# The recurrent layer of a graph model on one core: the second half's transposition in two parts, and the first cell sum ahead of the second sum

## The chip, the cores and the metric

The kernel runs on one core of a Trainium2 chip. The metric is the device time of one execution, in microseconds (us); lower is better. Before the change, three runs took 6657.48, 6666.86 and 6675.07 us; the median is 6666.86 us.

## What is computed

The reference is a small model over 1250 nodes with 512 features each: a layer norm, graph attention and a mixing layer, then an LSTM that reads the 1250 nodes as one sequence (batch 1), a second layer norm, a graph convolution with linear attention, and two levels of experts. The change lies in the LSTM alone. Cut to what matters:

```python
def step(carry, x_t):
    h_prev, c_prev = carry
    combined = jnp.concatenate((x_t, h_prev), axis=1)
    f_t = jax.nn.sigmoid(combined @ W_f + b_f)
    i_t = jax.nn.sigmoid(combined @ W_i + b_i)
    c_tilde = jnp.tanh(combined @ W_c + b_c)
    c_t = f_t * c_prev + i_t * c_tilde
    o_t = jax.nn.sigmoid(combined @ W_o + b_o)
    h_t = o_t * jnp.tanh(c_t)
    return ((h_t, c_t), h_t)
```

Here x_t and h have 512 elements, so a step is a product of a vector of 512 with a matrix of 512 x 2048, and each step needs the h of the one before.

## The kernel before

The LSTM is the function `rows_and_lstm`, written as one program per engine; engines wait for each other on semaphores. The part of each gate that comes from x_t is computed ahead of time for chunks of 256 nodes, as row work that lies between the steps of the chunk before (102 steps of each chunk carry a piece of it). The 1250 steps themselves all do the same, written out where row work lies beside them and as a loop of two steps elsewhere.

The 512 elements of h stand as 4 columns of 128, and the work of a step is split into two **halves**, half 0 (columns 0 and 1) and half 1 (columns 2 and 3). The numbers 0 and 1 behind a name below are the half.

- **PE** (`rows`, L1607) multiplies h by the weights. A weight row is f16 in two terms (high and low), h too; one call of `rows` issues 16 products of 128 columns, each in one of four column strips of the array. A step (`step` on PE) waits for half 0 of h (`s_h[0]`), does three calls, waits for half 1 (`s_h[1]`), does two more and signals `s_gates[0]` (80 products in all), then three more and signals `s_gates[1]` (128 products). After these, `unread` issues products that nobody reads.
- **DVE** turns each half's 32 rows of sums in PSUM into columns (`to_columns`, the transposition, L1856: 128 partitions x 128 elements, 4 gates of 32), adds three terms per gate (`add_up`, the sum R, L1862), and, when ACT has taken the tanh, forms the products of the cell (`cell_terms`, called terms here, L1868), the output gate (`open_gate`, go, L1873), the new cell (`cell_sum`, L1879), and from its tanh the high f16 part of h (`high`, L1886), the full h (L1887) and the low part (`low`, L1892). `low` signals `s_h`.
- **ACT** takes the tanh of the gates of half 0 and of half 1 (L1732; a sigmoid is a tanh of half the argument), then the tanh of cell 0 and of cell 1 (L1737), lays the next step's input into the columns (L1720) and keeps h (L1742). Its order is that of its program:

```python
for q in range(2):
    act.wait_ge(s_sum[q], t + 1)
    act.activation(th[:, 2 * q:2 * q + 2, 1:], ..., ACT.Tanh, ...).then_inc(s_tanh[q], 1)
for q in range(2):
    act.wait_ge(s_cell[q], t + 1)
    act.activation(tc[:, 2 * q:2 * q + 2], th[:, 2 * q:2 * q + 2, 0], ACT.Tanh, ...)
```

What sets DVE's order is the function `step` of its program: the transposition and sum of half 0, the transposition of half 1, terms0, go0, the sum of half 1, cell sum 0, and then the rest.

Of the kernel before, what the change touches and what calls it, by code (L numbers as in the profile page):

```python
# [33 lines left out]
GATES = 4  # L34
# [1366 lines left out]
def on_dve(i):  # L1401
    return (WO <= i < LNF and i % 2 == 1 or i - LNF in (1, 2, *range(4, 12)) or i - LNL in (1, 2, *range(4, 12))
            or FF1 + 2 <= i <= FF2 and (i % 2 == 0 or i - FF1 in (3, 5, 7, 9)) or FF2 <= i < LNL and i % 2 == 1)
# [16 lines left out]
def rows_and_lstm(g, d, x, h, acc, wo_w2, w1, columns, late, spare_rows, spare_column, scale, h_scale):  # L1420
# [7 lines left out]
    with ExitStack() as s0:  # L1428
# [23 lines left out]
        turn = acc[:, 0:16 * 2 * SPREAD].rearrange("p (a q g e) -> p a q g e", a=2, q=2, g=GATES)  # L1452
# [7 lines left out]
        def scratch(c):  # L1460
# [4 lines left out]
        banks = [[s0.enter_context(nc.psum_tensor(f"l_bank{i}{q}", [P, 512], F32)) for q in range(2)]  # L1465
                 for i in range(2)]
# [4 lines left out]
        def pair(name):  # L1471
            return [sem(f"{name}{q}") for q in range(2)]

        s_gates, s_turned, s_sum, s_tanh, s_terms, s_open, s_cell, s_tcell, s_full, s_h = [
            pair(n) for n in ("gates", "turned", "sum", "tanh", "terms", "open", "cell", "tcell", "full", "h")]
# [301 lines left out]
        def _(dve):  # L1777
# [71 lines left out]
                                  denom[:, 0, r, :].unsqueeze(2).broadcast_to([P, H, D]),  # L1849
                                  ALU.mult).then_inc(s_divided, 1)  # L1850

            def to_columns(t, par, q):
                dve.wait_ge(s_gates[q], t + 1)
                if q == 0:
                    dve.wait_ge(s_input, t + 1)
                dve.transpose(turn[:, par, q, :, 1:33],  # L1856
                              banks[par][q][:, 0:128].rearrange("p (m r) -> p m r", r=32)).then_inc(s_turned[q], 1)

            def add_up(t, par, q):
                dve.wait_ge(s_turned[q], t + 1)  # L1860
                three = turn[:, par, q, :, :].rearrange("p g (v e) -> p v g e", e=SPREAD)[:, :, :, 0:3]
                dve.tensor_reduce(z[:, q, :].rearrange("p (v g) -> p v g", g=GATES), three, AX.X,  # L1862
                                  ALU.add).then_inc(s_sum[q], 1)

            def cell_terms(t, q):
                two = slice(2 * q, 2 * q + 2)
                dve.wait_ge(s_tanh[q], t + 1)
                dve.scalar_tensor_tensor(terms[:, two, :], th[:, two, 1:3], 1.0, th[:, two, 0:GATES + 1:GATES],  # L1868
                                         ALU.add, ALU.mult).then_inc(s_terms[q], 1)

            def open_gate(t, q):
                two = slice(2 * q, 2 * q + 2)
                dve.scalar_tensor_tensor(go[:, two], th[:, two, 3], 1.0, half_h[:, :], ALU.add,  # L1873
                                         ALU.mult).then_inc(s_open[q], 1)

            def cell_sum(t, q):
                two = slice(2 * q, 2 * q + 2)
                dve.wait_ge(s_terms[q], t + 1)
                dve.scalar_tensor_tensor(th[:, two, 0], terms[:, two, 0], 0.5, terms[:, two, 1], ALU.mult,  # L1879
                                         ALU.add).then_inc(s_cell[q], 1)  # L1880

            def high(t, par, q):
                two = slice(2 * q, 2 * q + 2)
                dve.wait_ge(s_tcell[q], t + 1)
                dve.wait_ge(s_open[q], t + 1)
                dve.tensor_tensor(hp[:, 1 - par, two, 30], go[:, two], tc[:, two], ALU.mult)  # L1886
                dve.tensor_tensor(full[:, par, two], go[:, two], tc[:, two], ALU.mult).then_inc(s_full[q], 1)  # L1887

            def low(t, par, q):
                two = slice(2 * q, 2 * q + 2)  # L1890
                dve.wait_ge(s_full[q], t + 1)
                dve.tensor_tensor(hp[:, 1 - par, two, 31], full[:, par, two], hp[:, 1 - par, two, 30],  # L1892
                                  ALU.subtract).then_inc(s_h[q], 1)

            def step(t, par, c=0, i=None):
                to_columns(t, par, 0)
                add_up(t, par, 0)
                to_columns(t, par, 1)
                cell_terms(t, 0)
                open_gate(t, 0)  # L1900
                add_up(t, par, 1)
                cell_sum(t, 0)
                cell_terms(t, 1)
                high(t, par, 0)
                cell_sum(t, 1)
                low(t, par, 0)
                open_gate(t, 1)
                high(t, par, 1)
                low(t, par, 1)
                if i is not None and on_dve(i):  # L1910
                    rows_step(c, i)
# [29 lines left out]
            for c in range(1, CHUNKS):  # L1941
                a = (c - 1) * W
                for t in range(a - 2 if a else 0, a):
                    step(t, t % 2)
                for i in range(STEPS):
                    step(a + i, i % 2, c, i)
                with dve.Fori(a + STEPS, a + W - 2, 2) as t:
                    step(t, 0)
                    step(t + 1, 1)
# [587 lines left out]
```

## Time and profile before

| | us |
|---|---|
| median of three runs | 6666.86 |
| lowest and highest | 6657.48, 6675.07 |
| the profiled execution | 6656.73 |
| its span, first to last instruction | 6655.0 |
| busy: PE, DVE, ACT in it | 5273.7, 3805.2, 1884.5 |
| first to last transposition of the recurrence | 1329.4 to 5677.0 |

The profile is of one execution. A duration in its rows runs from an instruction's start to the end of its writing, so that on DVE and ACT one instruction can start before the last one's end; from start to start one reads how fast an engine goes through its queue. The bracket behind a row in order of time is idle time of the engine before it, and what ended that.

### The profile page before, as it was taken

How to read it: one execution, taken by the hardware profiler on the slowest of the kernel's cores; microseconds unless marked ns; L12 is line 12 of the kernel's file. 1: busy time of each engine (PE TensorE's matmuls, PEld its weight loads, DVE VectorE, ACT ScalarE, POOL GpSimd, SP SyncE). 2: the span in 40 equal slices, each digit the busy share in tenths (PEclk: the TensorE clock that was granted, in tenths of full speed). 3: DMA queues.
4: the chain of work that ended last, by engine and by line, in shares of the span. 5: the costliest groups of instructions: out<-in, count | busy, mean ns of one | idle time of the engine just before them, and what ended most of it. 6: DMA issues, size and time to landing. Idle time of an engine off the chain costs nothing. (4 is left out here: it accounts for less than half of the span.)

```text
span 6655.0 us, 407364 instructions
## 1 busy us (share of the span) xinstructions
PE 5273.7 (79%) x179297; PEld 3622.4 (54%) x179297; DVE 3805.2 (57%) x22336; ACT 1884.5 (28%) x8915; POOL 678.1 (10%) x716
## 2 busy tenths in 40 slices
PE   1697947789877788777887778887777777887999
PEld 1243424566655666555665556665555555554545
DVE  6408757566666666665666666666666666574111
ACT  1112038433333333333333333333333333200000
POOL 0635435100000000000000000000000000251000
PEclk8799979999999999999999999999999999997999
DMA  2216455200000000000000000000000000221100
GB/s 77 85 51 156 123 141 160 90 24 29 9 0 0 10 30 23 0 0 7 27 29 0 0 0 20 29 12 0 0 0 0 0 0 0 79 80 51 67 32 16
DMA packets 172057, 242.24 MB, mean 36 GB/s; under 512 B 90361, under 2 KB 130937, under 8 KB 167826
## 3 DMA queue, kind: packets, MB, share of 16 engines
q0 software_dynamic: 41952, 116.33, 6.3%
q1 hardware_dynamic: 129714, 120.73, 5.8%
q8 instruction: 242, 3.96, 0.2%
q14 instruction: 149, 1.22, 0.1%
HBM read 224.38 MB, written 12.61 MB: 36 GB/s over the span
## 5 line engine op out<-in xcount | busy, mean ns | idle before, releaser
L1607 PE MATMUL l_bank<-l_w,l_hp 128*32 128x128 f16 x160000 | 2495.9, 220 | 817.6 <-DVE l_hp L1892 783.5
L1607 PEld LDWEIGHTS l_bank<-l_w,l_hp 128*32 128x32 f16 x160000 | 2257.9, 97 | 1430.8 <-DVE l_hp L1892 1372.2
L1856 DVE STREAM_TRANSPOSE agg<-l_bank 128x128 f32<-128x128 f32 x2500 | 792.5, 317 | 1196.2 <-PE l_bank L1607 1028.0
L1732 ACT ACTIVATE l_th<-l_z 128x8 f32<-128x8 f32 x2500 | 523.8, 210 | 2173.2 <-DVE l_z L1862 2173.2
L1617 PE MATMUL l_spare<-l_w 128*2 128x512 f16 x12312 | 889.3, 379 | 16.0 <-issue 15.9
L2078 POOL DMA_INDIRECT ga_rows<-r_table,dst_t x176 | 166.8, 948 | 4654.8 <-DMA r_table<-c_r 4528.9
L1737 ACT ACTIVATE l_tc<-l_th 128x2 f32<-128x2 f32 x2500 | 490.7, 196 | 466.3 <-DVE l_th L1879 466.3
L1868 DVE SCALAR_TENSOR_TENSOR l_terms<-l_th 128x4 f32<-128x4 f32 x2500 | 357.2, 143 | 256.9 <-ACT l_th L1732 256.9
L1886 DVE TENSOR_TENSOR l_hp<-l_go,l_tc 128x2 f16<-128x2 f32 x2500 | 422.0, 169 | 132.2 <-ACT l_tc L1737 1.4
L1862 DVE TENSOR_REDUCE l_z<-agg 128x8 f32<-128x24 f32 x2500 | 447.3, 179 | 42.6
L1892 DVE TENSOR_TENSOR l_hp<-l_full,l_hp 128x2 f16<-128x2 f32 x2500 | 422.3, 169 | 44.1 <-DVE l_full L1887 0.6
L1887 DVE TENSOR_TENSOR l_full<-l_go,l_tc 128x2 f32<-128x2 f32 x2500 | 385.8, 154 | 1.3 <-issue 1.3
L1879 DVE SCALAR_TENSOR_TENSOR l_th<-l_terms 128x2 f32<-128x2 f32 x2500 | 384.7, 154 | 1.1 <-issue 1.1
L1873 DVE SCALAR_TENSOR_TENSOR l_go<-l_th,l_half_h 128x2 f32<-128x2 f32 x2500 | 379.9, 152 | 0.1
L1742 ACT ACTIVATE xn<-l_full 128x4 f32 (+1 forms) x1250 | 261.6, 209 | 313.9 <-DVE l_full L1887 313.9
L1617 PEld LDWEIGHTS l_spare<-l_w 128*2 128x2 f16 x12312 | 260.6, 84 | 129.8 <-issue 21.6
L1289 PE MATMUL at_bank<-at_rows,at_onehot 128*128 128x512 f32 x352 | 203.8, 662 | 104.1 <-DVE at_rows L1262 59.2
L1720 ACT ACTIVATE agg<-l_xp 128x16 f32 (+1 forms) x1251 | 279.0, 223 | 0.2 <-issue 0.2
L2454 DVE TENSOR_TENSOR e_hid<-e_relu,e_chosen 128x1024 f32<-128x1024 f32 (+1 forms) x36 | 37.7, 1047 | 345.3 <-ACT e_relu L2442 345.3
L1550 PE MATMUL l_row_bank<-l_xp,w 128*128 128x256 f32 x704 | 197.4, 407 | 19.6 <-ACT l_xp L1699 10.3
L2408 PE MATMUL e_y<-e_hid,e_w 128*128 128x512 f32 (+1 forms) x576 | 212.4, 522 | 0.0
L2391 PE MATMUL e_h<-xn,e_w 128*128 128x512 f32 (+1 forms) x576 | 212.0, 521 | 0.0
(428 smaller groups left out, 4926.9 us busy)
## 6 DMA issues: line engine op xcount, KB each, us to landing
w<-in_g_W SPq DMA_DIRECT2D x128, 128.0 KB, 2.1
w<-in_l_Wx SPq DMA_DIRECT2D x128, 128.0 KB, 2.1
keys<-in_src_by_tile SPq DMA_DIRECT2D x7, 1344.0 KB, 6.6
e_w<-in_e_W SPq DMA_DIRECT2D x2, 4096.0 KB
e_chosen<-chosen SPq DMA_DIRECT2D x24, 256.0 KB, 6.0
wh<-in_l_Wh SPq DMA_DIRECT2D x1, 4096.0 KB, 17.5
late<-in_l_Wh SPq DMA_DIRECT2D x1, 4096.0 KB, 18.8
late<-in_l_Wx SPq DMA_DIRECT2D x1, 4096.0 KB, 12.5
```

The costliest lines, as they stand in the source:

```text
L1607: mm = pe.matmul(banks[par][q][32 * j:32 * j + 32, 0:128], hp[:, par, k, 30 - 30 * v:62 - 30 * v], w16[:, half, k, j, 256 * q + 128 * v:25 ...
L1617: pe.matmul(spare[32 * j:32 * j + 2, 0:512], w16[:, 0, k, j, 0:2], w16[:, 0, k, j, :], start=True, stop=True)
L1732: act.activation(th[:, 2 * q:2 * q + 2, 1:], z[:, q, :].rearrange("p (j m) -> p j m", m=GATES), ACT.Tanh, scale=2.0 ** -Z_BITS).then_inc(s ...
L1737: act.activation(tc[:, 2 * q:2 * q + 2], th[:, 2 * q:2 * q + 2, 0], ACT.Tanh, scale=0.5).then_inc(s_tcell[q], 1)
L1856: dve.transpose(turn[:, par, q, :, 1:33], banks[par][q][:, 0:128].rearrange("p (m r) -> p m r", r=32)).then_inc(s_turned[q], 1)
L1862: dve.tensor_reduce(z[:, q, :].rearrange("p (v g) -> p v g", g=GATES), three, AX.X, ALU.add).then_inc(s_sum[q], 1)
L1868: dve.scalar_tensor_tensor(terms[:, two, :], th[:, two, 1:3], 1.0, th[:, two, 0:GATES + 1:GATES], ALU.add, ALU.mult).then_inc(s_terms[q], 1)
L1873: dve.scalar_tensor_tensor(go[:, two], th[:, two, 3], 1.0, half_h[:, :], ALU.add, ALU.mult).then_inc(s_open[q], 1)
L1879: dve.scalar_tensor_tensor(th[:, two, 0], terms[:, two, 0], 0.5, terms[:, two, 1], ALU.mult, ALU.add).then_inc(s_cell[q], 1)
L1886: dve.tensor_tensor(hp[:, 1 - par, two, 30], go[:, two], tc[:, two], ALU.mult)
L1887: dve.tensor_tensor(full[:, par, two], go[:, two], tc[:, two], ALU.mult).then_inc(s_full[q], 1)
L1892: dve.tensor_tensor(hp[:, 1 - par, two, 31], full[:, par, two], hp[:, 1 - par, two, 30], ALU.subtract).then_inc(s_h[q], 1)
```

## The change

In `step` of DVE's program, the transposition of half 1 is issued as two instructions: the first takes gates 0 and 1 (64 of the 128 columns) and waits for `s_gates[1]`, the second takes gates 2 and 3 and signals `s_turned[1]`, for which the sum of half 1 waits. terms0 stands between them. Cell sum 0 stands ahead of the sum of half 1 and no longer behind it. The transposition of half 0 stays whole.

```diff
--- before.py
+++ after.py
@@ -1849,12 +1849,15 @@
                                   denom[:, 0, r, :].unsqueeze(2).broadcast_to([P, H, D]),
                                   ALU.mult).then_inc(s_divided, 1)
 
-            def to_columns(t, par, q):
-                dve.wait_ge(s_gates[q], t + 1)
+            def to_columns(t, par, q, gates=slice(0, GATES)):
+                if gates.start == 0:
+                    dve.wait_ge(s_gates[q], t + 1)
                 if q == 0:
                     dve.wait_ge(s_input, t + 1)
-                dve.transpose(turn[:, par, q, :, 1:33],
-                              banks[par][q][:, 0:128].rearrange("p (m r) -> p m r", r=32)).then_inc(s_turned[q], 1)
+                ins = dve.transpose(turn[:, par, q, gates, 1:33],
+                                    banks[par][q][:, 0:128].rearrange("p (m r) -> p m r", r=32)[:, gates, :])
+                if gates.stop == GATES:
+                    ins.then_inc(s_turned[q], 1)
 
             def add_up(t, par, q):
                 dve.wait_ge(s_turned[q], t + 1)
@@ -1895,11 +1898,12 @@
             def step(t, par, c=0, i=None):
                 to_columns(t, par, 0)
                 add_up(t, par, 0)
-                to_columns(t, par, 1)
+                to_columns(t, par, 1, slice(0, 2))
                 cell_terms(t, 0)
+                to_columns(t, par, 1, slice(2, GATES))
                 open_gate(t, 0)
+                cell_sum(t, 0)
                 add_up(t, par, 1)
-                cell_sum(t, 0)
                 cell_terms(t, 1)
                 high(t, par, 0)
                 cell_sum(t, 1)
```

On DVE, this is the order of one step before, from the transposition of half 0 on (L1856 the transpositions, L1862 the sums, L1868 terms, L1873 go0, L1879 cell sum 0, L1886 the high part of half 0):

```order
L1856 STREAM_TRANSPOSE agg<-l_bank 128x4x32
L1862 TENSOR_REDUCE l_z<-agg 128x8
L1856 STREAM_TRANSPOSE agg<-l_bank 128x4x32
L1868 SCALAR_TENSOR_TENSOR l_terms<-l_th 128x4
L1873 SCALAR_TENSOR_TENSOR l_go<-l_th,l_half_h 128x2
L1862 TENSOR_REDUCE l_z<-agg 128x8
L1879 SCALAR_TENSOR_TENSOR l_th<-l_terms 128x2
L1868 SCALAR_TENSOR_TENSOR l_terms<-l_th 128x4
L1886 TENSOR_TENSOR l_hp<-l_go,l_tc 128x2
```

And this is the same stretch of DVE's order in the changed program, where three lines have been added above, so that L1857 is the transposition, L1865 the sum, L1871 terms, L1876 go, L1882 the cell sum, L1889 the high part:

```order
L1857 STREAM_TRANSPOSE agg<-l_bank 128x4x32
L1865 TENSOR_REDUCE l_z<-agg 128x8
L1857 STREAM_TRANSPOSE agg<-l_bank 128x2x32
L1871 SCALAR_TENSOR_TENSOR l_terms<-l_th 128x4
L1857 STREAM_TRANSPOSE agg<-l_bank 128x2x32
L1876 SCALAR_TENSOR_TENSOR l_go<-l_th,l_half_h 128x2
L1882 SCALAR_TENSOR_TENSOR l_th<-l_terms 128x2
L1865 TENSOR_REDUCE l_z<-agg 128x8
L1871 SCALAR_TENSOR_TENSOR l_terms<-l_th 128x4
L1889 TENSOR_TENSOR l_hp<-l_go,l_tc 128x2
```

The transposition of half 1 has become two of half the width around terms0, and go0 and cell sum 0 stand between its second part and the sum of half 1. From terms1 on, nothing has moved. Each step has one DVE instruction more.

On ACT, one step reads so in the changed program, as before (L1720 the input, L1732 the tanh of the gates of both halves, L1737 the tanh of both cells, L1742 the kept h):

```order
L1720 ACTIVATE agg<-l_xp 128x2x2x4
L1732 ACTIVATE l_th<-l_z 128x2x4 x2
L1737 ACTIVATE l_tc<-l_th 128x2 x2
L1720 ACTIVATE agg<-l_xp 128x2x2x4
L1742 ACTIVATE xn<-l_full 128x4
```

Here and on PE nothing has moved; the tanh of cell 0 stands behind the gate tanh of both halves.

## Rows read from the trace of the kernel before

**Rows 1.** The page: span, and busy time of each engine with share and instructions.

```profile
span 6655.0 us, 407364 instructions
PE 5273.7 (79%) x179297; PEld 3622.4 (54%) x179297; DVE 3805.2 (57%) x22336; ACT 1884.5 (28%) x8915; POOL 678.1 (10%) x716
```

**Rows 2.** The page, costliest groups: calls, busy, mean ns, idle before and releaser.

```profile
L1607 PE MATMUL l_bank<-l_w,l_hp 128*32 128x128 f16 x160000 | 2495.9, 220 | 817.6 <-DVE l_hp L1892 783.5
...
L1856 DVE STREAM_TRANSPOSE agg<-l_bank 128x128 f32<-128x128 f32 x2500 | 792.5, 317 | 1196.2 <-PE l_bank L1607 1028.0
...
L1887 DVE TENSOR_TENSOR l_full<-l_go,l_tc 128x2 f32<-128x2 f32 x2500 | 385.8, 154 | 1.3 <-issue 1.3
```

**Rows 3.** Line L1856, the transpositions: ns min/median/max, first and last start.

```profile
L1856 DVE STREAM_TRANSPOSE agg<-l_bank x2500: 316/317/319, 1329.4 to 5677.0; 128x128 f32<-128x128 f32 x193
```

**Rows 4.** Waits in the recurrence, 1325 to 5682 us: total, times, longest us.

```profile
PE l_bank L1607 <- DVE l_hp L1892: 783.5, 1224, 1.2
ACT l_tc L1737 <- DVE l_th L1879: 466.3, 1250, 0.7
```

**Rows 5.** Instructions in order of time, 3505.0 to 3508.6: start us, us, instruction.

```profile
3505.10 1.97 PE L1607 MATMUL l_bank<-l_w,l_hp 128*32 128x128 f16 x128 [0.80 <-DVE l_hp L1892]
...
3505.48 0.17 DVE L1892 TENSOR_TENSOR l_hp<-l_full,l_hp 128x2 f16<-128x2 f32 x1
...
3506.45 0.32 DVE L1856 STREAM_TRANSPOSE agg<-l_bank 128x128 f32<-128x128 f32 x1 [0.80 <-PE l_bank L1607]
3506.80 0.18 DVE L1862 TENSOR_REDUCE l_z<-agg 128x8 f32<-128x24 f32 x1
...
3507.02 0.21 ACT L1732 ACTIVATE l_th<-l_z 128x8 f32<-128x8 f32 x1 [1.25 <-DVE l_z L1862]
3507.12 0.32 DVE L1856 STREAM_TRANSPOSE agg<-l_bank 128x128 f32<-128x128 f32 x1
3507.36 0.12 DVE L1868 SCALAR_TENSOR_TENSOR l_terms<-l_th 128x4 f32<-128x4 f32 x1
3507.41 0.15 DVE L1873 SCALAR_TENSOR_TENSOR l_go<-l_th,l_half_h 128x2 f32<-128x2 f32 x1
3507.47 0.18 DVE L1862 TENSOR_REDUCE l_z<-agg 128x8 f32<-128x24 f32 x1
3507.57 0.15 DVE L1879 SCALAR_TENSOR_TENSOR l_th<-l_terms 128x2 f32<-128x2 f32 x1
3507.69 0.21 ACT L1732 ACTIVATE l_th<-l_z 128x8 f32<-128x8 f32 x1 [0.46 <-DVE l_z L1862]
3507.80 0.19 ACT L1737 ACTIVATE l_tc<-l_th 128x2 f32<-128x2 f32 x1
3507.93 0.17 DVE L1868 SCALAR_TENSOR_TENSOR l_terms<-l_th 128x4 f32<-128x4 f32 x1 [0.21 <-ACT l_th L1732]
3508.02 0.17 DVE L1886 TENSOR_TENSOR l_hp<-l_go,l_tc 128x2 f16<-128x2 f32 x1
3508.10 0.15 DVE L1887 TENSOR_TENSOR l_full<-l_go,l_tc 128x2 f32<-128x2 f32 x1
3508.17 0.15 DVE L1879 SCALAR_TENSOR_TENSOR l_th<-l_terms 128x2 f32<-128x2 f32 x1
3508.29 0.17 DVE L1892 TENSOR_TENSOR l_hp<-l_full,l_hp 128x2 f16<-128x2 f32 x1
3508.36 0.20 ACT L1737 ACTIVATE l_tc<-l_th 128x2 f32<-128x2 f32 x1 [0.37 <-DVE l_th L1879]
...
3508.51 0.29 PE L1607 MATMUL l_bank<-l_w,l_hp 128*32 128x128 f16 x8 [0.80 <-DVE l_hp L1892]
```

**Rows 6.** Groups by shape, 1400 to 5700 us: two lengths of one operation.

```profile
L1810 DVE TENSOR_TENSOR edge<-edge 128x256 f32<-128x256 f32 x23 | 9.7, 423 | 0.5
...
L1794 DVE TENSOR_TENSOR xn<-x,l_stat 128x512 f32<-128x512 f32 x8 | 5.5, 683 | 0.0
```

**Rows 7.** Windows, a quiet stretch: busy time by engine, PEclk the granted clock.

```profile
3500.00:4000.00 500.00, 383.12 (x20477) 290.55 (x20468) 306.57 (x2348) 155.54 (x881) 0.00 (x0) 1.00 0.00 0
```

## The prediction

> **What bounds the kernel now.** I read the page first: of a span of 6655.0 us no engine is busy throughout, PE has 79% and DVE 57% [rows 1], and the costliest lines, L1607, L1856 and the small ones after them, have 2500 calls or 64 times as many: they are the 1250 steps of the recurrence, two halves each [rows 2]. The first and the last transposition lie 4348 us apart [rows 3], so two thirds of the kernel are one chain of steps. The waits say who closes the loop of a step: in 1224 of 1250 steps PE's first product waits for DVE's l_hp (783.5 us in all) [rows 4]. PE is not the limit; it waits for DVE, which waits for PE.
>
> One quiet step in order of time shows the loop [rows 5]. All in us after 3500, names as in the code, 0 and 1 for the halves: products start at 5.10 and run 1.97, to 7.07. The transposition of half 0 starts at 6.45, its sum at 6.80, its tanh at 7.02. The transposition of half 1 starts at 7.12, 0.05 after PE's last product: R0 (the sum of half 0) had left DVE free near 6.90, so PE sets this start. Then terms0 7.36, go0 7.41, the sum of half 1 (R1) 7.47, cell sum 0 7.57; on ACT tanh1 7.69 and behind it the tanh of cell 0 at 7.80; on DVE terms1 7.93, the high part of h0 8.02, full 8.10, the low part 8.29, and PE's next product at 8.51. So one turn is 2.02 (first product to the transposition of half 1) + 0.35 (to R1) + 0.22 (to tanh1) + 0.11 (to the tanh of cell 0) + 0.22 (to the high part) + 0.27 (to the low part) + 0.22 (to PE) = 3.41 us.
>
> Two things matter. R1 starts 0.35 after its transposition, and R0 too starts 0.35 after its own (6.45 to 6.80) with nothing between them on DVE: R1 is held by its transposition being finished, not by terms0 and go0. And the tanh of cell 0, which belongs to the first half, stands behind tanh1 in ACT's order; cell sum 0 starts at 7.57, and from the other half (cell sum 1 at 8.17, its tanh at 8.36) one needs 0.19 to the tanh, so it could have gone at 7.76. It went 0.11 after tanh1. The loop closes through the **second** half's sum.
>
> **The change, part by part.** Nothing on PE or ACT is moved; on DVE one instruction more per step and another order.
>
> *Transposition in two parts.* Before: 0.24 from its start to the next instruction (7.12 to 7.36), 0.35 to the sum that needs it. tanh0 ends at 7.23, so terms0 was ready some 0.1 earlier and the 0.24 is the transposition's own. No row shows 64 columns. Streaming rows give a slope: TENSOR_TENSOR of 512 and 256 elements took 683 and 423 ns [rows 6], 1.02 ns per element, so 64 columns fewer save 65 ns: the half then takes 317 - 65 = 252 ns, 0.17 to the next instruction and 0.28 until its sum may start. Cheap end: cost in proportion to the columns (0.12 and 0.18). Dear end: a half costs what the whole does (0.24 and 0.35). I take the slope, because it comes from one operation at two lengths on the same engine; against the cheap end stands a two-element operation that still takes 154 ns [rows 2], as much as that end would give 64 columns (158).
>
> One page speaks against splitting. The Trainium skill ("VectorE: DVE Perf Modes", section "The TRN2 errata") puts a VectorE instruction reading PSUM at 120 cycles plus one per element at 0.96 GHz, and says that many small tiles pay the latency each. By it, as an estimate, the whole is 258 ns and a half 192, the split costs 125 ns a step, 0.125 x 1224 = 153 us, and the time would be 6810 us. The trace has 317 ns for the whole, not 258; no run here shows the half yet.
>
> *terms0 between the parts.* With the transposition of half 1 started at 0 (PE sets it as before): terms0 at 0.17 (its tanh is ready at 7.23 + 0.03, that is 0.14), the second part 0.04 behind it (terms0 to go0: 7.36 to 7.41), at 0.21.
>
> *go0 and cell sum 0 ahead of R1.* go0 follows the second part at 0.21 + 0.17 = 0.38, cell sum 0 at 0.42, and R1 is free to leave the queue at 0.42 + 0.07 (full to cell sum 1, 8.10 to 8.17) = 0.49. Its operand is finished at 0.21 + 0.28 = 0.49 too. So the cell sum costs nothing as long as the second part covers it; without that cover it would cost its 0.07. Its wait for terms0, new at this place, is met: terms0 began at 0.17 and takes up to 0.17. Behind it on DVE stand R1 and, through R1, tanh1, so a wait there would go straight into the loop.
>
> *The sum.* R1 starts 0.49 to 0.50 after the transposition's start instead of 0.35: **+0.15 us a step**, where the two rounded sums leave 0.14 to 0.15. Everything behind R1 hangs on tanh1 and moves with it: terms1 (0.24 after tanh1 begins) and the tanh of cell 0 (0.11) both lead to the high part at 0.33. What the change gains, terms0 0.07 earlier and cell sum 0 at 0.42 instead of 0.45, ends at the tanh of cell 0, which is late by R1's delay. The second half stays hidden: its l_hp is done 0.55 after PE's start (5.65), and PE needs it after 48 of 128 products, 0.74.
>
> 0.15 x 1224 steps in which PE waits for DVE = 184 us; the other 26 steps may hide it, up to 4 us. Against the profiled execution, 6656.7 us (span 6655.0): **6841 us**. That execution lies 10 us under the median of the three runs (6666.9), inside their spread of 18 us; a measurement can tell about 0.3%, 20 us.
>
> **Rivals.**
> 1. *A half is as dear as the whole.* Second part at 0.24 + 0.04 = 0.28, R1 at 0.63: +0.28 x 1224 = 343 us, **7000 us**. For it: most of the cost of short operations is fixed (154 ns for two elements). Against: elements do cost time in [rows 6].
> 2. *A half costs half.* terms0 then waits for its tanh, 0.14; second part at 0.18; go0 0.30, cell sum 0.34, R1 at 0.41 by the queue: +0.06 x 1224 = 73 us, **6730 us**. Even so it is slower: no split can start R1 before the second part is done, and that part begins 0.18 late.
> 3. *The other side: the loop closes through the first half.* PE starts on half 0 alone, and a half 1 that is 0.15 late would still be hidden (0.74 - 0.55 = 0.19). If the tanh of cell 0 were released by its own cell sum, it would start at 0.42 + 0.19 = 0.61 instead of 0.68 after the transposition: -0.07 x 1224 = -86 us, **6571 us**. For it: the waits name l_th, the cell sum, as the only releaser of that line [rows 4]. Against: in the step the 0.37 so labelled stands before the second cell tanh only, and the first comes 0.11 behind tanh1. It decides at one point: whether the tanh of cell 0 can start before tanh1 does. ACT's order, which the change leaves alone, says no, and on DVE terms1 stands ahead of the high part as well.
> 4. *The clock falls*, since PE's idle time before the products (0.80) grows by 0.15. In quiet stretches the granted clock is 1.00, the 2.4 GHz level, with that gap in every step [rows 7]. At 1.2 GHz the 1.97 us of products would double: +1.97 x 1224 = 2411 us, about 9070 us.
>
> That the change does not do what it says is out: in the order of the changed program every step has two half-width transpositions with terms0 between them.
>
> **How the numbers follow.** Forecast 0.82; rival 1 0.07; rival 2 0.06; rival 3 0.04; rival 4 0.01. The time is the forecast's. The range goes down to rival 2, 6730, and up to a half that is midway between the slope and the dear end, +0.215 x 1224 = 263 us, 6920; rivals 1, 3 and 4 (0.12) stay outside. Slower by over 0.3%: all but rival 3, 0.96. Rival 3 is faster, 0.03, with 0.01 of it for a gain that PE's own pace eats, within 0.3%.
>
> **What would show it.** In the changed profile: 2500 transpositions of 64 columns near 0.25 us beside 1250 of 0.317; a step of 3.56 us; R1 0.49 to 0.50 after the first half-width part; the tanh of cell 0 still 0.11 behind tanh1; PE's wait for l_hp near 0.95. If the step grows but R1's distance does not, the loop is not the one that I read; if a half takes 0.3 us, rival 1; if the tanh of cell 0 starts ahead of tanh1, rival 3; if products slow down, rival 4.

## The result and the profile after

The changed kernel took 6820.75 us (median of 8 runs, 6818.39 to 6826.73); the kernel before, beside it, 6667.26 us (8 runs, 6657.48 to 6675.07). The ratio is 1.0232, 95% interval 1.0221 to 1.0243: **slower** by 153.5 us, inside the range 6730 to 6920 and 20 us under the forecast of 6841.

One quiet step of the changed kernel in order of time (start us, us, instruction; compare [rows 5]):

```profile
3700.02 1.97 PE L1607 MATMUL l_bank<-l_w,l_hp 128*32 128x128 f16 x128 [0.94 <-DVE l_hp L1895]
...
3701.37 0.32 DVE L1857 STREAM_TRANSPOSE agg<-l_bank 128x128 f32<-128x128 f32 x1 [0.80 <-PE l_bank L1607]
3701.72 0.18 DVE L1865 TENSOR_REDUCE l_z<-agg 128x8 f32<-128x24 f32 x1
3701.94 0.21 ACT L1732 ACTIVATE l_th<-l_z 128x8 f32<-128x8 f32 x1 [1.25 <-DVE l_z L1865]
3702.04 0.25 DVE L1857 STREAM_TRANSPOSE agg<-l_bank 128x64 f32<-128x64 f32 x1
3702.22 0.13 DVE L1871 SCALAR_TENSOR_TENSOR l_terms<-l_th 128x4 f32<-128x4 f32 x1
3702.26 0.24 DVE L1857 STREAM_TRANSPOSE agg<-l_bank 128x64 f32<-128x64 f32 x1
3702.42 0.12 DVE L1876 SCALAR_TENSOR_TENSOR l_go<-l_th,l_half_h 128x2 f32<-128x2 f32 x1
3702.46 0.15 DVE L1882 SCALAR_TENSOR_TENSOR l_th<-l_terms 128x2 f32<-128x2 f32 x1
3702.53 0.18 DVE L1865 TENSOR_REDUCE l_z<-agg 128x8 f32<-128x24 f32 x1
3702.75 0.21 ACT L1732 ACTIVATE l_th<-l_z 128x8 f32<-128x8 f32 x1 [0.60 <-DVE l_z L1865]
3702.86 0.19 ACT L1737 ACTIVATE l_tc<-l_th 128x2 f32<-128x2 f32 x1
...
3703.57 1.97 PE L1607 MATMUL l_bank<-l_w,l_hp 128*32 128x128 f16 x128 [0.94 <-DVE l_hp L1895]
```

Read it from the first half-width part at 2.04 (us after 3700). terms0 is at 0.18 and the second part at 0.22; R1 (the sum of half 1) follows at 0.49, where it stood at 0.35. tanh1 comes 0.22 behind R1, and the tanh of cell 0 0.11 behind tanh1, both as before. The rest of the loop has kept its lengths: 2.02 from PE's first product to the transposition of half 1, and 1.04 from R1 to PE. The turn is 3.55 instead of 3.41, and PE's bracket has grown from 0.80 to 0.94.

The waits of the recurrence say the same for all steps ([rows 4] had 783.5 us in 1224 waits, 0.64 each; here it is 0.78 each):

```profile
PE l_bank L1607 <- DVE l_hp L1895: 962.6, 1233, 1.2
```

And the groups by shape (count, busy us, mean ns) price the parts: 247 ns for 64 columns beside 317 for 128.

```profile
L1857 DVE STREAM_TRANSPOSE agg<-l_bank 128x64 f32<-128x64 f32 x2500 | 575.3, 247 | 204.3 <-PE l_bank L1607 35.8
L1857 DVE STREAM_TRANSPOSE agg<-l_bank 128x128 f32<-128x128 f32 x1250 | 396.6, 317 | 979.3 <-PE l_bank L1607 977.8
```

### The profile page after: what moved, and what is told of

Same layout as the page of the kernel before. It is cut to its first block and busy times, and to the rows that moved or that the text cites. A ratio compares the mean times of both kernels' runs of the same rounds, so it can differ in the third digit from the quotient of the medians.

```text
span 6821.5 us, 408614 instructions
## 1 busy us (share of the span) xinstructions
PE 5265.6 (77%) x179297; PEld 3619.4 (53%) x179297; DVE 3898.2 (57%) x23586; ACT 1884.1 (28%) x8915; POOL 681.0 (10%) x716
## 5 line engine op out<-in xcount | busy, mean ns | idle before, releaser
L1607 PE MATMUL l_bank<-l_w,l_hp 128*32 128x128 f16 x160000 | 2486.9, 220 | 992.8 <-DVE l_hp L1895 962.6
L1857 DVE STREAM_TRANSPOSE agg<-l_bank 128x64 f32<-128x64 f32 (+1 forms) x3750 | 971.9, 270 | 1183.6 <-PE l_bank L1607 1013.7
L1732 ACT ACTIVATE l_th<-l_z 128x8 f32<-128x8 f32 x2500 | 523.3, 209 | 2340.7 <-DVE l_z L1865 2340.7
L1737 ACT ACTIVATE l_tc<-l_th 128x2 f32<-128x2 f32 x2500 | 490.4, 196 | 467.9 <-DVE l_th L1882 467.9
L1871 DVE SCALAR_TENSOR_TENSOR l_terms<-l_th 128x4 f32<-128x4 f32 x2500 | 363.5, 145 | 343.5 <-ACT l_th L1732 343.5
L1889 DVE TENSOR_TENSOR l_hp<-l_go,l_tc 128x2 f16<-128x2 f32 x2500 | 423.1, 169 | 131.0 <-issue 0.5
L1865 DVE TENSOR_REDUCE l_z<-agg 128x8 f32<-128x24 f32 x2500 | 446.5, 179 | 42.6
L1882 DVE SCALAR_TENSOR_TENSOR l_th<-l_terms 128x2 f32<-128x2 f32 x2500 | 384.3, 154 | 0.6 <-issue 0.6
L1742 ACT ACTIVATE xn<-l_full 128x4 f32 (+1 forms) x1250 | 261.6, 209 | 312.0 <-DVE l_full L1890 312.0
L1876 DVE SCALAR_TENSOR_TENSOR l_go<-l_th,l_half_h 128x2 f32<-128x2 f32 x2500 | 339.9, 136 | 0.1
L1720 ACT ACTIVATE agg<-l_xp 128x16 f32 (+1 forms) x1251 | 279.0, 223 | 0.2 <-issue 0.2
```

The source lines that it names most:

```text
L1607: mm = pe.matmul(banks[par][q][32 * j:32 * j + 32, 0:128], hp[:, par, k, 30 - 30 * v:62 - 30 * v], w16[:, half, k, j, 256 * q + 128 * v:25 ...
L1732: act.activation(th[:, 2 * q:2 * q + 2, 1:], z[:, q, :].rearrange("p (j m) -> p j m", m=GATES), ACT.Tanh, scale=2.0 ** -Z_BITS).then_inc(s ...
L1857: ins = dve.transpose(turn[:, par, q, gates, 1:33], banks[par][q][:, 0:128].rearrange("p (m r) -> p m r", r=32)[:, gates, :])
```

## The experiments

The runs were taken at two times, each beside its own runs of the kernel before. That took 6682.95 us beside four of the experiments: split only, order only, the parts back to back, and the first kernel of the section on the first half. It took 6676.61 us beside the others. So each experiment is told as a difference to the kernel before of its own time; the change itself is +153.5 us. Times within a step count from the start of half 1's transposition, or of its first part.

### Split only: cell sum 0 back behind the sum of half 1

```diff
                 open_gate(t, 0)
-                cell_sum(t, 0)
                 add_up(t, par, 1)
+                cell_sum(t, 0)
```

> The split and terms0 between its parts are kept; cell sum 0 goes back behind the sum of half 1 (R1). My theory: R1 is held by the second part being finished, 0.21 + 0.28 = 0.49 us after the first part's start, with or without the cell sum ahead of it; cell sum 0 then starts near 0.59, its tanh could go at 0.78, and tanh1 + 0.11 = 0.82 still holds it. So the time of the changed kernel, 6821 us, within 12 us, and a step of 3.56 us. Rival: the moved cell sum is what costs (0.07 us a step ahead of R1); then about 86 us less, 6735 us. Rival: the cell sum's earlier place is worth something; then slower than 6821 us.

6830.86 us, ratio 1.0226 (1.0209 to 1.0244), +148 us: the change's own cost, within the intervals of both. The step shows why the cell sum was free. R1 stands at 0.49 after the first part in both, and here nothing stands on DVE between go0 at 0.38 and R1. What R1 waits for is the end of the second part, at 0.46 (0.22 + 0.24); it starts 0.03 behind it:

```profile
3701.75 0.25 DVE L1857 STREAM_TRANSPOSE agg<-l_bank 128x64 f32<-128x64 f32 x1
3701.92 0.13 DVE L1871 SCALAR_TENSOR_TENSOR l_terms<-l_th 128x4 f32<-128x4 f32 x1
3701.97 0.24 DVE L1857 STREAM_TRANSPOSE agg<-l_bank 128x64 f32<-128x64 f32 x1
3702.13 0.12 DVE L1876 SCALAR_TENSOR_TENSOR l_go<-l_th,l_half_h 128x2 f32<-128x2 f32 x1
3702.24 0.18 DVE L1865 TENSOR_REDUCE l_z<-agg 128x8 f32<-128x24 f32 x1
```

### Order only: a whole transposition, cell sum 0 ahead of the sum of half 1

```diff
                 open_gate(t, 0)
+                cell_sum(t, 0)
                 add_up(t, par, 1)
-                cell_sum(t, 0)
```

> The kernel before with a whole transposition, and only cell sum 0 ahead of R1. My theory: terms0 starts 0.24 after the transposition, its result serves the cell sum 0.19 later, at 0.43, and R1 stands behind that wait and starts at 0.50 instead of 0.35: 0.15 x 1230 steps = 185 us, about 6850 us. So the order alone, without the split to cover it, would cost as much as the whole change. Rival: the order costs nothing and the split everything; then 6667 us. Rival: the cell sum costs only its own 0.07 ahead of R1; then about 6750 us.

6806.39 us, ratio 1.0187 (1.017 to 1.0204), +123 us. Without the second part to cover it, the cell sum does cost, but the number was off: I had put its wait for terms0 at 0.19 from start to start. The trace has 0.15:

```profile
3702.96 0.32 DVE L1856 STREAM_TRANSPOSE agg<-l_bank 128x128 f32<-128x128 f32 x1
3703.20 0.12 DVE L1868 SCALAR_TENSOR_TENSOR l_terms<-l_th 128x4 f32<-128x4 f32 x1
3703.24 0.15 DVE L1873 SCALAR_TENSOR_TENSOR l_go<-l_th,l_half_h 128x2 f32<-128x2 f32 x1
3703.35 0.16 DVE L1879 SCALAR_TENSOR_TENSOR l_th<-l_terms 128x2 f32<-128x2 f32 x1
3703.43 0.17 DVE L1862 TENSOR_REDUCE l_z<-agg 128x8 f32<-128x24 f32 x1
```

R1 is at 0.47 instead of 0.35, so 0.12 a step; the prediction had put a cell sum without cover at 0.07. Either edit alone is a loss, and their losses do not add: in the change the cell sum runs while the second part drains.

### Two parts back to back, terms0 behind both

```diff
                 to_columns(t, par, 1, slice(0, 2))
-                cell_terms(t, 0)
                 to_columns(t, par, 1, slice(2, GATES))
+                cell_terms(t, 0)
                 open_gate(t, 0)
-                cell_sum(t, 0)
                 add_up(t, par, 1)
+                cell_sum(t, 0)
```

> The transposition in two parts of 64 columns, one right behind the other; terms0, go0, R1 and cell sum 0 behind them in the order of before. It prices the split by itself. My theory: second part at 0.17, R1 at 0.17 + 0.28 = 0.45 instead of 0.35: 0.10 x 1230 = 123 us, about 6790 us, a step of 3.51 us; the remaining 0.04 of the change is terms0 between the parts. Rival: the fixed share that the Trainium skill's page on VectorE gives, 0.125 us, about 6820 us, so that terms0 between the parts would cost nothing. Rival: terms0's place is the whole cost; then 6667 us.

6752.57 us, ratio 1.0103 (1.0086 to 1.012), +70 us, little more than half of what I expected. In the rows two transpositions on end are merged into one line:

```profile
3703.46 0.38 DVE L1857 STREAM_TRANSPOSE agg<-l_bank 128x64 f32<-128x64 f32 x2
3703.77 0.12 DVE L1871 SCALAR_TENSOR_TENSOR l_terms<-l_th 128x4 f32<-128x4 f32 x1
3703.81 0.15 DVE L1876 SCALAR_TENSOR_TENSOR l_go<-l_th,l_half_h 128x2 f32<-128x2 f32 x1
3703.88 0.18 DVE L1865 TENSOR_REDUCE l_z<-agg 128x8 f32<-128x24 f32 x1
```

The groups by shape of this run put the mean of a part lower than in the change, where it is 247 ns:

```profile
L1857 DVE STREAM_TRANSPOSE agg<-l_bank 128x64 f32<-128x64 f32 x2500 | 475.0, 228 | 211.9 <-PE l_bank L1607 43.7
```

By itself in the trace, the first part takes 0.25, as in the change, and the second 0.21. The second is recorded at 0.17, where I expected it, but ends at 0.38, some 0.04 sooner than a part of 0.25 would have. R1 follows that end, at 0.42, 0.07 late. The split by itself is thus about half of the change's 0.14; the other half is terms0 between the parts. An estimate of 0.125 us for one further instruction that reads PSUM, by the fixed 120 cycles at 0.96 GHz of the Trainium skill ("VectorE: DVE Perf Modes", section "The TRN2 errata"), is not what a split costs here: the trace shows 0.07, since the second part begins 0.17 behind the first, while that still runs until 0.25. That the prediction's estimate from this figure, 6810 us, lies closer to the measured time than the forecast is luck: 0.07 for the split and as much for terms0 happen to add up to nearly the same.

### terms0 and go0 between the parts

```diff
                 cell_terms(t, 0)
-                to_columns(t, par, 1, slice(2, GATES))
                 open_gate(t, 0)
+                to_columns(t, par, 1, slice(2, GATES))
                 cell_sum(t, 0)
```

> The changed kernel with go0 between the two parts too, behind terms0. My theory: each small operation between the parts puts the second part off by the 0.04 that lies between terms0 and the next instruction, and the first one costs 0.04 more since the second part can follow the first directly at 0.14 but terms0 only at 0.17: second part at 0.26, R1 at 0.26 + 0.28 = 0.54, 0.19 over the kernel before per step, about 225 us over it. Rival: only the turn from transposition to another kind of operation costs; then as the change, about 150 us over it.

6916.01 us, ratio 1.0356 (1.0339 to 1.0373), +239 us. The second part is 0.29 behind the first instead of 0.22, so go0 adds 0.07, not the 0.04 that I took from [rows 5]; R1 is at 0.56:

```profile
3700.38 0.25 DVE L1857 STREAM_TRANSPOSE agg<-l_bank 128x64 f32<-128x64 f32 x1
3700.55 0.12 DVE L1871 SCALAR_TENSOR_TENSOR l_terms<-l_th 128x4 f32<-128x4 f32 x1
3700.60 0.15 DVE L1876 SCALAR_TENSOR_TENSOR l_go<-l_th,l_half_h 128x2 f32<-128x2 f32 x1
3700.67 0.24 DVE L1857 STREAM_TRANSPOSE agg<-l_bank 128x64 f32<-128x64 f32 x1
...
3700.94 0.18 DVE L1865 TENSOR_REDUCE l_z<-agg 128x8 f32<-128x24 f32 x1
```

With the run before, one reading fits all three kernels. A 64-column part holds DVE's queue for 0.14 and a small operation for 0.07 to 0.08, and the start recorded for whatever stands right behind a transposition is late by some 0.03 to 0.04. Back to back the second part then starts at 0.14, recorded as 0.17; with terms0 between at 0.14 + 0.08 = 0.22; with both at 0.14 + 0.08 + 0.07 = 0.29. A record that starts late should be short by as much, and it is: 0.21 for the second part back to back (0.24 to 0.25 elsewhere), 0.12 for a small operation right behind a part (0.15 to 0.16 elsewhere). So 0.17 and 0.04 were never two prices; only their sum was. That such a start is late, rather than the work shorter, is a reading that no run shows by itself.

### The cut after one gate: 32 and 96 columns

```diff
-                to_columns(t, par, 1, slice(0, 2))
+                to_columns(t, par, 1, slice(0, 1))
                 cell_terms(t, 0)
-                to_columns(t, par, 1, slice(2, GATES))
+                to_columns(t, par, 1, slice(1, GATES))
```

> The changed kernel with the cut after one gate: parts of 32 and 96 columns instead of 64 and 64. My theory: a part costs a fixed share plus 1.02 ns per column, so the place of the cut does not matter: terms0 at 0.14 (0.174 less 32 ns, and its tanh is ready then), second part at 0.18, finished 0.31 later, R1 at 0.49 as with two equal parts; 150 us over the kernel before, within 12 us. Rival: narrow parts are no cheaper than 64 columns; then R1 at 0.52 and about 210 us over it. Rival: cost in proportion to columns; then R1 at 0.45 and about 120 us over it.

6870.59 us, ratio 1.0287 (1.0269 to 1.0304), +194 us: 41 us more than with two equal parts, which I had said would be equal.

```profile
3703.00 0.22 DVE L1857 STREAM_TRANSPOSE agg<-l_bank 128x32 f32<-128x32 f32 x1
3703.14 0.16 DVE L1871 SCALAR_TENSOR_TENSOR l_terms<-l_th 128x4 f32<-128x4 f32 x1
3703.22 0.28 DVE L1857 STREAM_TRANSPOSE agg<-l_bank 128x96 f32<-128x96 f32 x1
...
3703.53 0.18 DVE L1865 TENSOR_REDUCE l_z<-agg 128x8 f32<-128x24 f32 x1
```

The prices per column held: 219 ns for 32 (of this run's groups by shape, 276 for 96), in line with 247 for 64. But the second part again starts at 0.22: terms0 cannot start before its tanh, ready at 0.14, and takes its 0.08. Here terms0 stands clear of the part before it, and its record has its full length, 0.16. The narrow first part gains nothing, and the wide second part ends 0.03 to 0.04 later. R1 is at 0.53. The rival that came near in time (210 us, narrow parts no cheaper) had another reason, which the 219 ns rule out.

### The first half freed from the second

```diff
                 for q in range(2):
                     act.wait_ge(s_sum[q], t + 1)
                     act.activation(th[:, 2 * q:2 * q + 2, 1:],
...
-                for q in range(2):
                     act.wait_ge(s_cell[q], t + 1)
...
-                cell_terms(t, 1)
                 high(t, par, 0)
+                cell_terms(t, 1)
                 cell_sum(t, 1)
                 low(t, par, 0)
```

> The changed kernel, with the tanh of cell 0 ahead of tanh1 on ACT and the high part of half 0 ahead of terms1 on DVE, so that the first half no longer waits for the second. My theory: tanh of cell 0 at 0.42 + 0.19 = 0.61 after the first part, high part at 0.83, low part at 1.10 instead of 1.31; but tanh1 then stands behind the cell tanh and starts near 0.73, and the low part of half 1 comes near 1.89, later than PE's 48 covering products end, so that PE waits 0.12 inside its products. A step of about 3.46 us, about 60 us over the kernel before: 6728 us. Rival: the loop closes through the first half alone; then a step of 3.34, 6580 us. Rival: ACT's order does not matter; then 6821 us.

6770.2 us, ratio 1.0131 (1.0114 to 1.0148), +87 us. ACT's order matters: the tanh of cell 0 started 0.61 after the first part, as I had said, and this kernel is faster than the change. But the low part of half 0 came at 1.27, not 1.10: I had overlooked that it stood behind cell sum 1, which waits for terms1. The next kernel swaps those two as well:

```diff
-                cell_sum(t, 1)
                 low(t, par, 0)
+                cell_sum(t, 1)
```

> The run before with the tanh of cell 0 ahead of tanh1 left one thing in the way: cell sum 1, which waits for terms1, stood ahead of the low part of half 0. Here the low part goes ahead of cell sum 1. My theory: low part of half 0 at 1.12 after the first part, PE starts at 1.34; the low part of half 1 stays at 1.89, ready for PE at 2.11, while PE has done its 48 covering products at 2.01 and waits 0.10 inside the products: a step of 3.46 us, 0.05 over the kernel before, about 60 us over it. Rival: the loop closes through the first half alone, then 3.36 us a step and about 65 us under the kernel before. Rival: PE's start is not what counts; then no change against the run before, 3.50 us a step.

6732.79 us, ratio 1.0079 (1.0059 to 1.0098), +56 us where 60 was expected:

```profile
3700.44 2.08 PE L1607 MATMUL l_bank<-l_w,l_hp 128*32 128x128 f16 x128 [0.74 <-DVE l_hp L1894]
...
3702.57 0.25 DVE L1856 STREAM_TRANSPOSE agg<-l_bank 128x64 f32<-128x64 f32 x1
...
3703.18 0.20 ACT L1736 ACTIVATE l_tc<-l_th 128x2 f32<-128x2 f32 x1 [0.50 <-DVE l_th L1881]
3703.29 0.20 ACT L1732 ACTIVATE l_th<-l_z 128x8 f32<-128x8 f32 x1
...
3703.68 0.17 DVE L1894 TENSOR_TENSOR l_hp<-l_full,l_hp 128x2 f16<-128x2 f32 x1
3703.76 0.16 DVE L1881 SCALAR_TENSOR_TENSOR l_th<-l_terms 128x2 f32<-128x2 f32 x1
...
3703.91 0.85 PE L1607 MATMUL l_bank<-l_w,l_hp 128*32 128x128 f16 x48 [0.74 <-DVE l_hp L1894]
...
3704.46 0.17 DVE L1894 TENSOR_TENSOR l_hp<-l_full,l_hp 128x2 f16<-128x2 f32 x1
```

PE now starts 1.34 after the first part, sooner than in the kernel before (8.51 - 7.12 = 1.39 in [rows 5]), and the step is still longer, 3.47: the products take 2.08 instead of 1.97, for PE stops after the 48 that half 0 covers and waits for half 1, whose low part is done at 4.63. (In the trace, the 49th product starts 0.14 behind the 48th; the others follow each other within 0.06.) So the first half can be brought forward, but then the second half becomes the bound at once. Its low part starts 1.89 after the first half-width part, against 1.77 in the kernel before (8.51 - 7.12 + 0.38 in [rows 5]) and 1.91 in the change: the new order costs tanh1 only 0.01 (0.72 after the first part, 0.71 in the change), and the rest of the delay is there in the change too. None of these kernels beats the one before. The new order with a whole transposition was not run.

### The kernel before once more

> The kernel before, profiled on the chip of these runs. A quiet step of 3.41 us as in the profile that the prediction used; if the recurrence as a whole is longer than 4348 us here, that tells why medians on this chip differ by less from the experiments than the steps do.

6680.93 us (one run). Its quiet step is the same as in the profile of the prediction, as expected: 3.413 us is the median in both traces, from one transposition of half 1 to the next. The recurrence as a whole is longer than in the profile of the prediction, 4366.0 us against 4347.6 [rows 3]:

```profile
L1856 DVE STREAM_TRANSPOSE agg<-l_bank x2500: 316/317/319, 1336.5 to 5702.5; 128x128 f32<-128x128 f32 x193
```

And this is what its products waited for (both of PE's queues, us in total and times); in the first profile the same rows have 83.8 us and 163 times for the line "issue", and in the changed kernel's 75.5 and 139:

```profile
  DVE l_hp L1892: 2156.6, 2459
  issue: 112.1, 206
```

One kernel thus differs by 18 us between two executions. The quiet steps are alike, so the 18 us lie in the 160 or so longer ones, beside more time in which PE waits for nothing that the profile shows.

## Why the prediction was right, and where it was off

- **The loop.** It closes through the sum of half 1, as read: R1 went from 0.35 to 0.49 and the step from 3.41 to 3.55, everything else unmoved. The experiments that leave ACT's order alone show it step by step. In the traces' quiet steps R1 is late by 0.06 (back to back), 0.12 (order only), 0.14 (split only), 0.14 (the change), 0.18 (uneven cut) and 0.21 (two between), and the step is longer by 0.06, 0.11, 0.14, 0.14, 0.18 and 0.21. The two kernels of the section on the first half show the other side of it: only when ACT's order is changed does the tanh of cell 0 leave tanh1.
- **The half's price.** 247 ns measured, 252 predicted from the slope of [rows 6]; rivals 1 and 2 fall with it.
- **terms0 between the parts.** The second part starts at 0.22, predicted 0.21. The sum was right to 0.01; its two terms, by the reading above, were not: not 0.17 + 0.04 but 0.14 + 0.08. In the change this makes no difference. It does in three experiments: with the parts back to back, with two operations between and with the uneven cut R1 stood at 0.42, 0.56 and 0.53, where 0.45, 0.54 and 0.49 were expected, and their times were 53 us under, 14 over and 44 over what was expected.
- **The cell sum costs nothing** under the second part's cover: R1 is at 0.49 with it and without it (+153.5 and +148 us). Without the cover it costs 0.12, and there the prediction missed: it had 0.07, the cell sum's own time, but the cell sum also waits for terms0, 0.15 from start to start.
- **Rival 3** falls for this change: the tanh of cell 0 stands 0.11 behind tanh1. Its point of decision, whether the tanh of cell 0 can start before tanh1, was not enough: in the two kernels of the section on the first half it does, and the step is still longer than before, as the low part of half 0 and then half 1 hold PE.
- **The clock** stayed: the granted clock is 1.00 from 3500 to 4000 us as in [rows 7], the 2.4 GHz level, and the products of a quiet step take 1.97 with PE's gap at 0.94.
- **The sum** was mis-sized by 20 to 30 us: 6841 against 6820.75, and +184 against a difference of the medians of 153.5. The 30 us have three parts. PE's wait grew by 179.1 us (783.5 to 962.6) and not by 184, as the quiet step grew by 0.143 (3.413 to 3.556) and not by 0.15. From first to last transposition (1330.9 to 5845.6 in the changed kernel) the recurrence grew by 167.1 us, to 4514.7, so 12 us were given back elsewhere; here the term "the other 26 steps may hide it, up to 4 us" was too small. And the profiled executions do not lie alike: that of the kernel before is 10.5 us under its median, that of the change (6823.21) 2.5 over it, which is the other 13.
- **What is given back** varies by execution: the second profile of the kernel before is 18.4 us longer than the first, and against that one the change's recurrence grew by only 148.7 us. The experiments give back too: two between has +239 us where 0.212 in each of 1250 steps would be 265, and order only +123 where 0.114 would be 142. Six profiles of the experiments go one way. In order of the quiet step (before again, back to back, order only, split only, uneven cut, two between) the line "issue" of the same rows has 112.1, 102.3, 89.5, 77.0, 76.3 and 68.7 us. That fits stops of PE that a longer wait for DVE partly hides; but the first profile of the kernel before, with 83.8 us, lies off this order, and what makes PE stop is not shown.

## What to carry to other kernels

In a chain of steps, find the loop first: write the starts of one step as lengths that add up to the period, and an edit's price is what it moves on that loop, times the steps. An instruction that the loop waits for is worth splitting only if what is put between its parts is more urgent than its end; here the urgent thing was the end, and the operation brought forward went to wait behind it on ACT. And do not read a queue's prices from one neighbouring pair of starts: read the sum over two or three instructions, or the end that the next one waits for, or measure one with another neighbour.

## What the runs showed of the hardware that was not expected

- Right behind a transposition on DVE, rows come out short: a small operation has 0.12 us instead of 0.15 to 0.16, a second 64-column transposition 0.21 instead of 0.24 to 0.25. Both are recorded 0.17 behind the first part, and the starts of what follows fit a queue that was held for only 0.14.
- The sum that reads a transposition starts 0.03 to 0.04 us behind its end, in the kernel before, in the change and in all experiments but the order-only kernel, where the cell sum holds it longer.
- A transposition of f32 sums out of PSUM took 219, 247, 276 and 317 ns for 32, 64, 96 and 128 columns: near 1 ns per column over a fixed 185 ns or so, of which a second part right behind the first put off the sum by only 0.07 us.
